# Two of 25 columns of a neighbour gather picked by TensorE in layer 0, and one picked column combined early in the attention stages

### What does this kernel compute?

```python
h = jnp.maximum(_layernorm(x, axis=-1), 0.0)
# layer 0
e_proj = edge_attr @ Wl + bl
msg = jax.nn.relu(h[src] + e_proj)
agg = jax.ops.segment_sum(msg, dst, num_segments=x.shape[0])
x = x + (h + agg) @ Wn + bn
h = jnp.maximum(_layernorm(x, axis=-1), 0.0)
# attention, run twice
h2 = (x @ W.T).reshape(n, H, C)
alpha = jax.nn.leaky_relu(a_src[src] + a_dst[dst] + a_edge, 0.2)
amax = jax.ops.segment_max(alpha, dst, num_segments=n)
ex = jnp.exp(alpha - amax[dst])
den = jax.ops.segment_sum(ex, dst, num_segments=n)
out = jax.ops.segment_sum((ex / den[dst])[:, :, None] * h2[src], dst, num_segments=n)
```

### What does the change do?

In layer 0 GpSimd fetches 23 columns of a group, and TensorE picks the last two from the layer-normed node table after the relu of the setup, split into bf16 pieces ahead of the loop in the space of `h_nodes` and `x_nodes` (which are loaded again before the node stage). The projection goes in four parts instead of two, with the picks for the next group between them. The pick numbers are made ahead of the loop instead of in its middle. The counts are spread over 80 groups, 2, 1, 2 and 1 per group, and come after the picks on VectorE. In the attention stages `take_picked` and `make_hot` of column 0 for the next group move into the current one, ahead of the wait for the exponentials.

```diff
 FEW = G - PICKS
 ROWS = P // AHEAD
 LOADS = 32
-QHALF = QUADS // 2
+COUNTS = (2, 1, 2, 1)
+QHALF = (GROUPS - 1) // sum(COUNTS)
+PICKS_0 = 2
+FEW_0 = G - PICKS_0
+CUT_0 = 63
 PIECES = 3
 HC = C + 1
 ACC = H * HC
...
 CUT = 56
 PIECE_PARTS = slices((28, 28, 28, 14))
+RELU_PARTS = slices((7, 14, 14, 14, 14, 7, 14, 14))[::-1]
...
+
+    def relu_pieces(self, J):
+
+        n = PIECES * D
+        if J.stop <= CUT_0:
+            v = self.h_nodes[:, :, :].rearrange("p j c -> p (j c)").bitcast(BF16)
+        else:
+            v, J = self.x_nodes[:, :, :].rearrange("p j c -> p (j c)").bitcast(BF16), slice(J.start - CUT_0, J.stop - CUT_0)
+        return v[:, J.start * n:J.stop * n].rearrange("p (j s c) -> p j s c", s=PIECES, c=D)
+
+    def relu_picks(self):
+
+        v = self.x_nodes[:, :, :].rearrange("p j c -> p (j c)")
+        at = (NJ - CUT_0) * PIECES * D // 2
+        n = RUNS * P // 2
+        hots = [v[:, at + c * n:at + (c + 1) * n].bitcast(BF16).rearrange("p (b e) -> p b e", e=P) for c in range(PICKS_0)]
+        at += PICKS_0 * n
+        lane = v[:, at:at + PICKS_0 * P].rearrange("p (c e) -> p c e", e=P)
+        at += PICKS_0 * P
+        return hots, lane, v[:, at:at + RUN * D].rearrange("p (r c) -> p r c", c=D)
...
 def tiles_earlier(q, layer):
 
-    return tiles_in(q, G) + layer * tiles_in(q, FEW)
+    return tiles_in(q, FEW_0) + layer * tiles_in(q, FEW)
 
...
-    pick_src = m.area(at + 500, GROUPS, PICKS, dt=I32)
-    pick_place = m.area(at + 500 + GROUPS * PICKS, GROUPS, PICKS)
-    SPLIT = ((0, 13), (13, G))
-    proj = m.psum[:, 0:13 * D]
+    pick_place = m.area(at + 500, GROUPS, PICKS)
+    src_all = ew_all.bitcast(I32)
+    SPLIT = ((0, 7), (7, 13), (13, 19), (19, G))
+    SPLITS = len(SPLIT)
+    proj = m.psum[:, 0:7 * D]
+    ps_rows = m.psum[:, 512:512 + RUN * D].rearrange("p (r c) -> p r c", r=RUN)
     terms = m.psum[:, 1024:1024 + D * W].rearrange("p (c g) -> p c g", c=D)
-    BANK = 8
-
-    READY = 8
-    lanes = m.psum[:, 3072:3072 + LO]
+    ps_lane = m.psum[:, 3072:3072 + PICKS_0 * P].rearrange("p (c e) -> p c e", c=PICKS_0)
+    rests = [m.psum[:, at_rest:at_rest + 14 * D].rearrange("p (j c) -> p j c", c=D) for at_rest in (1024, 2048)]
+    hots, lane, chosen = m.relu_picks()
+
+    READY = AHEAD * SPLITS
+    lanes = m.psum[:, 3840:3840 + LO]
     ps_count = m.psum[0:HI, 3584:3584 + LO]
     ps_before = m.psum[0:HI, 3584 + LO:3584 + LO + 1]
...
-                    fetch_rows(nc, m, sp, rows_g[0], G - 1, m.relu_table, q * ROWS, rows_in)
+                    fetch_rows(nc, m, sp, rows_g[0], FEW_0 - 1, m.relu_table, q * ROWS, rows_in)
 
...
 
             def body(q, g, i, last=False):
                 pool.wait_ge(m.idx_in[q], 16 * (i + 1))
-                pool.wait_ge(projected, 2 * (4 * i + q) + 2)
+                pool.wait_ge(projected, SPLITS * (4 * i + q + 1))
                 pool.sem_inc(m.turn, 1)
-                for t in range(tiles_of(q, last, G)):
+                for t in range(tiles_of(q, last, FEW_0)):
                     pool.indirect_dma_start(rows_g[q][:, t, :], None, m.relu_table,
                                             bass.IndirectOffsetOnAxis(m.idx[:, q, t:t + 1], 0)).then_inc(gathered[q], 16)
 
...
 
+            def spread_lane(g):
+                pe.wait_ge(m.lane_ready, g + 1)
+                for c in range(PICKS_0):
+                    done = nc.tensor.matmul(ps_lane[:, c, :], lane[:, c, :], m.ident[:, :], start=True, stop=True)
+                done.then_inc(m.spread, 1)
+
+            def pick(g, c, first=0, end=RUNS):
+                if first == 0:
+                    pe.wait_ge(m.hot_ready, PICKS_0 * g + c + 1)
+                    pe.wait_ge(taken, PICKS_0 * g + c + 1)
+                for b in range(first, end):
+                    pieces = m.relu_pieces(slice(b * RUN, (b + 1) * RUN))
+                    for piece in range(PIECES):
+                        done = nc.tensor.matmul(ps_rows, hots[c][:, b, :], pieces[:, :, piece, :],
+                                                start=b == 0 and piece == 0, stop=b == RUNS - 1 and piece == PIECES - 1)
+                if end == RUNS:
+                    done.then_inc(m.picked, 1)
+
+            def project_part(q, g, i, part, last):
+
+                k = q % 2
+                lo, hi = SPLIT[part]
+                if part == 0:
+                    pe.wait_ge(attr_in[k], 16 * (2 * i + q // 2 + 1))
+                pe.wait_ge(relued, SPLITS * g + part + 1)
+                for t in range(lo, hi):
+                    nc.tensor.matmul(proj[:, (t - lo) * D:(t - lo + 1) * D], attr[k][:, t, :], m.w_edge[:, :],
+                                     start=t == lo, stop=False)
+                if part == 0:
+                    pe.wait_ge(gathered[q], 16 * tiles_before(q, i, last, FEW_0))
+                if part == SPLITS - 1:
+                    pe.wait_ge(combined, PICKS_0 * (g + 1))
+                    if alone(q) and not last:
+                        pe.wait_ge(rows_in, 16 * P * (i + 1))
+                nc.tensor.matmul(proj[:, 0:(hi - lo) * D], m.ident[:, :], rows_g[q][:, lo:hi, :].rearrange("p g c -> p (g c)"),
+                                 start=False, stop=True).then_inc(projected, 1)
+
             def project(q, g, i, last=False):
-
-                k = q % 2
-                pe.wait_ge(attr_in[k], 16 * (2 * i + q // 2 + 1))
-                for half, (lo, hi) in enumerate(SPLIT):
-                    pe.wait_ge(relued, 2 * g + half + 1)
-                    for t in range(lo, hi):
-                        nc.tensor.matmul(proj[:, (t - lo) * D:(t - lo + 1) * D], attr[k][:, t, :], m.w_edge[:, :],
-                                         start=(t - lo) % BANK == 0, stop=False)
-                    if half == 0:
-                        pe.wait_ge(gathered[q], 16 * tiles_before(q, i, last, G))
-                        if alone(q) and not last:
-                            pe.wait_ge(rows_in, 16 * P * (i + 1))
-                    for t in range(lo, hi, BANK):
-                        end = min(t + BANK, hi)
-                        last_one = nc.tensor.matmul(proj[:, (t - lo) * D:(end - lo) * D], m.ident[:, :],
-                                                    rows_g[q][:, t:end, :].rearrange("p g c -> p (g c)"),
-                                                    start=False, stop=True)
-                    last_one.then_inc(projected, 1)
+                project_part(q, g, i, 0, last)
+                if not last:
+                    pick(g + 1, 0, 0, RUNS // 2)
+                project_part(q, g, i, 1, last)
+                if not last:
+                    pick(g + 1, 0, RUNS // 2, RUNS)
+                project_part(q, g, i, 2, last)
+                if not last:
+                    spread_lane(g + 2)
+                    pick(g + 1, 1)
+                project_part(q, g, i, 3, last)
 
             def count_up(slot, nth, close=False):
 
@@ -883,33 +953,51 @@
 
             def first(q, g, i):
                 project(q, g, i)
-                for slot in range(2):
-                    count_up(slot, 2 * g + slot + 1)
+                pe.wait_ge(hot, sum(COUNTS) * i + sum(COUNTS[0:q + 1]))
+                for n in range(COUNTS[q]):
+                    nth = sum(COUNTS[0:q]) + n
+                    count_up(nth % 2, sum(COUNTS) * i + nth + 1)
 
             def between():
-                for nth in range(8 * QHALF + 1, GROUPS + 1):
+                for nth in range(sum(COUNTS) * QHALF + 1, GROUPS + 1):
                     count_up((nth - 1) % 2, nth, close=nth == GROUPS)
                 pe.wait_ge(totals_ready, 1)
                 nc.tensor.matmul(ps_before, m.before[0:HI, 0:HI], run_count[:, LO - 1:LO], start=True, stop=True).then_inc(before_ready, 1)
 
+            pe.wait_ge(m.split, len(RELU_PARTS))
+            spread_lane(0)
+            pick(0, 0)
+            spread_lane(1)
+            pick(0, 1)
             run_halves(pe, first, between, project)
...
 
         @blk.scalar
         def _(act):
+            def lay_out_keep(g):
+                act.wait_ge(scanned, g + 1)
+                nc.scalar.activation(keeps[:, :, 1:W], along(m.keep[:, bass.ds(g * G, G)], 1, D), ACT.Copy)
+
+            def relu_part(g, part):
+                lo, hi = SPLIT[part]
+                if part == 0:
+                    act.wait_ge(terms_free, g + 1)
+                act.wait_ge(projected, READY + SPLITS * g + part + 1)
+                nc.scalar.activation(terms[:, :, 1 + lo:1 + hi],
+                                     proj[:, 0:(hi - lo) * D].rearrange("p (g c) -> p c g", c=D), ACT.Relu).then_inc(relued, 1)
+
             def body(q, g, i, last=False):
                 k = q % 2
-                act.wait_ge(scanned, g + 1)
-                nc.scalar.activation(keeps[:, :, 1:W], along(m.keep[:, bass.ds(g * G, G)], 1, D), ACT.Copy)
-                act.wait_ge(terms_free, g + 1)
-                for half, (lo, hi) in enumerate(SPLIT):
```

(175 more changed lines are left out.)

26 lines of the change are left out of this document (9 added, 17 removed).

### What did one profiled run look like?

One profiled execution on the slowest core, in us unless ns is written; L12 is line 12 of the kernel. 1 busy time (PEld: TensorE's weight loads), 2 busy tenths in 40 slices (PEclk: granted clock), 3 DMA queues, 4 the chain that ended last, 5 costly groups with the idle time before them and its releaser, 6 DMA issues. The chain is left out here.

```text
span 11623.7 us, 186352 instructions
## 1 busy us (share of the span) xinstructions
PE 8914.9 (77%) x44423; PEld 4972.2 (43%) x44423; DVE 6944.8 (60%) x7451; ACT 2550.1 (22%) x2471; POOL 8554.7 (74%) x8978
## 2 busy tenths in 40 slices
PE   3555556445454459999999999946999999999993
PEld 2434444333333334444444444423444444444441
DVE  5554555111111138777877877844778778778784
ACT  1222222222222112222222222211222222222221
POOL 6777777777777667777777777756777777777774
PEclk8666666555555559999999999976999999999996
DMA  5333333333333212222222222211222222222222
GB/s 140 81 81 78 81 81 79 83 78 81 81 78 84 54 39 69 66 69 69 69 69 66 69 69 69 69 50 36 69 69 69 69 66 69 69 69 69 66 69 64
DMA packets 567808, 828.12 MB, mean 71 GB/s; under 512 B 362345, under 2 KB 367052, under 8 KB 557930
## 3 DMA queue, kind: packets, MB, share of 16 engines
q0 software_dynamic: 287008, 311.19, 14.9%
q10 hardware_dynamic: 100796, 342.32, 7.7%
q1 hardware_dynamic: 179118, 167.17, 6.5%
HBM read 462.92 MB, written 361.81 MB: 71 GB/s over the span
## 5 line engine op out<-in xcount | busy, mean ns | idle before, releaser
L1484 POOL DMA_INDIRECT stream<-att_table,idx x4030 | 3815.4, 947 | 1229.7 <-issue 1229.7
L826 POOL DMA_INDIRECT work<-relu_table,idx x3094 | 2932.0, 948 | 952.0 <-issue 943.1
L871 PE MATMUL psum<-work,ident 128*128 128x512 f32 x1000 | 745.0, 900 | 1678.1 <-DMA work<-relu_table,idx 1389.0
L1006 DVE TENSOR_TENSOR_SCAN work<-work,psum 128x1664 f32<-128x1664 f32 x125 | 452.6, 3621 | 2603.6 <-ACT psum L906 2603.6
L1484 POOL DMA_INDIRECT work<-att_table,idx x1346 | 1274.8, 947 | 453.4 <-issue 410.0
L1502 PE MATMUL psum<-h_nodes,dst_hi 128*128 128x476 bf16 x6000 | 1309.8, 374 | 144.2 <-DVE dst_hi L1607 143.9
L1502 PE MATMUL psum<-h_nodes,dst_lo 128*128 128x476 bf16 x6000 | 1259.5, 364 | 0.0
L1502 PE MATMUL psum<-h_nodes,one_hot 128*128 128x476 bf16 x6000 | 1258.4, 364 | 0.0
L863 PE MATMUL psum<-w_edge,stream 65*128 65x64 f32 x6250 | 1075.3, 350 | 179.2 <-ACT psum L906 179.2
L863 PEld LDWEIGHTS psum<-w_edge,stream 65*128 65x128 f32 x6250 | 1035.8, 262 | 340.6 <-ACT psum L906 338.9
L871 PEld LDWEIGHTS psum<-work,ident 128*128 128x128 f32 x1000 | 295.7, 325 | 1954.3 <-DMA work<-relu_table,idx 1272.8
(11 more groups left out here) (270 smaller groups left out, 9540.1 us busy)
## 6 DMA issues: line engine op xcount, KB each, us to landing
edge_rows<-work ACTq DMA_DIRECT2D x250, 900.0 KB
stream<-att_table ACTq DMA_DIRECT2D x7936, 0.3 KB
work<-att_table SPq DMA_DIRECT2D x7936, 0.3 KB
stream<-in_edge_attr SPq DMA_DIRECT2D x125, 800.0 KB
edge_sums<-work ACTq DMA_DIRECT2D x125, 800.0 KB, 3.5
stream<-att_table,idx POOLq DMA_INDIRECT x4030
work<-relu_table SPq DMA_DIRECT2D x3968, 0.2 KB
work<-relu_table,idx POOLq DMA_INDIRECT x3094
```

The source lines that it names most:

```text
L826: pool.indirect_dma_start(rows_g[q][:, t, :], None, m.relu_table, bass.IndirectOffsetOnAxis(m.idx[:, q, t:t + 1], 0)).then_inc(gathered[q] ...
L871: last_one = nc.tensor.matmul(proj[:, (t - lo) * D:(end - lo) * D], m.ident[:, :], rows_g[q][:, t:end, :].rearrange("p g c -> p (g c)"), s ...
L1006: nc.vector.tensor_tensor_scan(sums[k].rearrange("p c g -> p (c g)"), keeps.rearrange("p c g -> p (c g)"), terms.rearrange("p c g -> p (c ...
L1484: pool.indirect_dma_start(rows_g[q][:, t, :], None, m.att_table, bass.IndirectOffsetOnAxis(m.idx[:, q, t:t + 1], 0)).then_inc(gathered[q], 16)
```

### How long did it take before?

| what | us |
|---|---|
| median of 3 runs | 11616.46 (11612.68 to 11619.75) |
| the profiled execution's own time | 11625.47 |
| its span | 11623.7 |
| PE busy | 8914.9 (77%) |
| POOL busy | 8554.7 (74%) |
| DVE busy | 6944.8 (60%) |
| ACT busy | 2550.1 (22%) |

### Faster or slower?

Slower: a run takes 7.4% more time than it did.

The changed kernel takes 12478.34 us (12476.04 to 12484.27), the kernel before 11618.1 us on the same chip: a ratio of 1.0742, with a 95% interval of 1.0725 to 1.0759, or 860 us more. The span of the profiled execution is 12474.9 us.

What follows compares the result with a forecast made beforehand. The prediction took GpSimd's indirect copies to bound both edge loops before, and VectorE and TensorE waiting on each other in 80 groups after. It summed 11616 + 970 - 108 + 80 = 12558 us, predicting 12,560 us, range 12,150 to 12,950.

Steps and rivals of the forecast that it cites:

- What bounds the kernel before: Both edge loops: GpSimd's indirect copies, one every 1.25 us, set the time; 30.9 us a layer 0 group.
- The lockstep in the groups with counts: First 80 groups of layer 0: VectorE and TensorE wait for each other, 43 us a group, +970 us.
- its chain: First 80 groups, from one second pick to the next: 27.6 + 8.1 n us for n counts, 39.8 us on average.
- The clock term: First 80 groups: TensorE's idle stretch of 8 to 14 us drops the clock, about 3 us more a group.
- The picks' own cost: Layer 0, TensorE: 84 added matmuls of 448 columns a group, 0.198 us each, 16.6 us.
- The groups without counts: Last 45 groups of layer 0: TensorE needs about 26 to 28 us, copies still set the time, -108 us.
- the copies' floor: Layer 0: two copies fewer a group save 2.5 us, leaving at least 28.4 us a group.
- The fixed costs: Splitting the table ahead delays the start about 60 us; reloading the node tables costs about 20 us; +80 us.
- The attention stages: Both attention stages: VectorE's early combining takes nothing off GpSimd's copy queue, so it was given no gain.

### Why was the forecast right, and where its terms were off?

**The main cause.** The change makes the kernel slower because in the first 80 groups of layer 0 VectorE makes the counts' one-hots after it has taken the second picked column, and TensorE waits for them before it may start the next group. Moving those comparisons ahead of the picks, and nothing else, took the kernel from 12478 to 11524 us (one execution), 954 us less and below the 11617 us of the kernel before. In the trace TensorE stood idle 8.25 us in each group with one count and 14.24 us in each with two; with the comparisons first it did not wait for them, and a group took 29.0 us instead of 40.9.

**What bounds the kernel before: right.** The forecast said that GpSimd's indirect copies, one every 1.25 us, set all loops. In layer 0 the page before shows TensorE waiting for the copied rows:

```profile
L871 PE MATMUL psum<-work,ident 128*128 128x512 f32 x1000 | 745.0, 900 | 1678.1 <-DMA work<-relu_table,idx 1389.0
```

The changed kernel bore it out from the other side: as soon as two copies a group were gone and nothing else was in the way, 44 groups took 27.0 us each instead of 31.0. In the attention stages four groups have 86 copies, 107.5 us at 1.25 us each, and took 107.4 us. (The forecast's 480 copies in 600 us stand in none of its rows; the trace has them from 5000 to 5600 us, as 354 and 126.)

**The lockstep in the groups with counts: right in kind, its chain 1.6 us too long.** Forecast were 27.6 + 8.1 n us for a group with n counts, 39.8 us on average, plus 3 us for a low clock, so 43 us and +970 us over 80 groups. Measured were 40.9 us and +805 us over 79 steps. The clock term was right. From the start of the counts to the next wait for one-hots TensorE worked 29.0 and 30.3 us in the two groups of a set that follow two counts, and 27.8 and 31.8 us in the two that follow one. With the comparisons moved ahead, at a granted clock of 1.00, it took 27.6 us with two counts, and with one 26.2 us (an estimate: 27.6 less the difference of the counts' own 2.95 and 1.56 us). So the low clock cost 1.4, 2.7, 1.5 and 5.5 us, 2.8 us on average. Without it the chain came to 38.1 us instead of 39.8: the counts took 0.7 us less a group (1.9 us a count had been taken from rows at a mean granted clock of 0.63), the picks 0.7 us less, and VectorE's way from the second pick to the counts 0.3 us less. The Trainium skill, in "TensorE: Matmul & The Clock Gate", section "HAM oscillation — how this bites in real kernels", says that waits between bursts of matmuls bring the array back to half rate; the trace agrees, with 0.50 after the idle 8 us.

**The picks' own cost: nearly right.** Two columns were put at 84 matmuls of 0.198 us. The 42 matmuls of one column took 7.95 us in the changed kernel (1511.66 to 1519.61 us), 0.189 us each. The Trainium skill, in "TensorE: Matmul & The Clock Gate", section "Back-to-back issue gap", gives N/2.4 + 2.5 ns at full clock as the gap of a single matmul of N columns, 189 ns for 448 as an estimate, and says that in a stream of weight loads and matmuls it is too long at large N (131 ns for 512). Here the stream itself ran at 189 ns: the trace agrees with the formula and not with the shorter figure.

**The groups without counts: the gain was undersized.** Forecast was the copies' floor of 28.4 us a group, 108 us saved; measured 27.0 us and 178 us. The step that the forecast had wrong is that the copies would still set the time there. During the slow groups they had run ahead: the last copy of a group ended 141 to 150 us before its scan (12 to 15 us in most groups of the kernel before). TensorE, busy 783.05 of 800 us from 3550 us on, now set the pace and used up that store; the lead fell to about 80 us in group 86 and about 30 us in the last ten groups. The steps were 25.3 to 29.9 us, and only near the end, with the store used up, single steps of 32.4 to 32.8 us appeared. The same held when the slow groups were mended: 26.9 us.

**The fixed costs: 80 us forecast, 113 us measured.** The first scan starts 48.6 us later (60 forecast for the split of the node table and the first picks), the node stage with its reloads grew by 13.6 us (20 forecast). Not in the sum: the middle part, where five more groups of one-hots and counts follow each other and the next group's scan waits, a step of 78.9 us against 28.2 us. (In the kernel before the same part came after group 60, as a step of 56.5 us.)

**The attention stages: the step that failed.** The forecast gave the early combining nothing, because the copies set the time there. It cost 113 us: with that part alone taken back the kernel took 12365 us, 114 us less. One group in four waits for a column that ScalarE fetches row by row, whose last rows arrive 13.6 us after the previous scan, whatever VectorE does. The 3.8 us that VectorE saves at the head of that group end in this wait (4.01 us), and the same 3.8 us now stand behind it, where VectorE had waited only 1.9 us for the exponentials. The group's step grew from 24.9 to 27.0 us and four groups from 107.4 to 109.4 us; over the 60 full sets that is 122 us, of which the stages' last groups gave some 10 us back. With only the 1.8 us of the combining early and the one-hot where it was, the kernel took 12352 us and four groups 107.4 us: there what was moved fitted into the wait. The forecast's error was to read "no releaser but issue" on GpSimd's queue as if nothing else stood close behind: TensorE was busy 1482 of 1500 us there (5000 to 6500 us), and the path over ScalarE's row-by-row column and VectorE became the longer one with 2 us more.

**The sum.** +48.6 + 804.6 + 50.7 - 178.3 + 13.6 + 112.7 - 0.8 = +851 us between the spans, with +942 us forecast. Against the forecast the groups with counts cost 165 us less, the groups without counts gained 70 us more, and the start and the reloads cost 18 us less; the middle part and attention, unforeseen, took 163 us of these 253 us back. So the total, 80 us under the forecast, is nearer than its parts, and that is partly luck.

### What carries over to other kernels?

When two engines feed each other twice in one iteration (picks one way, counts the other), write down on each engine what it does between receiving and sending. Work that waits for nothing in this iteration, as the comparisons here, goes ahead of the wait and not between the two. Work moved into another engine's shadow is free only up to the length of that wait in the tightest group: read it per group, not as a mean. And an engine that is busy back to back shows what bounds the loop, not that the others have room.

### What did the runs show of the hardware that was not expected?

How soon the granted clock comes back after an idle stretch differs between groups that do the same work. After 8 us of idle time it was 0.50 at 1530.0 to 1532.8 us, 0.88 in the next 1.7 us and 1.00 from 1535.3 us on; in the other kind of group with one count, after the same 8.25 us of idle time and with the same 25 count matmuls, TensorE was busy from 1938.20 to 1949.00 us at 0.50 throughout. The low clock thus cost 1.4 to 5.5 us a group, 2.8 us on average, against 8 to 14 us of plain waiting. Why the two groups differ is not shown.
